# Delta rule: Gram products for the output norm, an unscaled copy of v, a new order on ScalarE, four heads in a round of TensorE's loop

**Profile.** The page is one execution under the profiler, slowest core; times in us unless marked ns, Lnnn a source line. Parts: engine busy times, 40 slices in busy tenths (PEclk is TensorE's granted clock), DMA queues, the critical chain, the costliest instruction groups (busy, mean ns, idle before and its releaser), DMA issues. The chain is left out here.

```text
span 2643.1 us, 96669 instructions
## 1 busy us (share of the span) xinstructions
PE 2301.5 (87%) x38362; PEld 1719.4 (65%) x38362; DVE 1664.2 (63%) x4410; ACT 1417.4 (54%) x3266; POOL 1168.1 (44%) x1478
## 2 busy tenths in 40 slices
PE   4969786699999999998999999899989999996696
PEld 2435464577777767777777777677777777775364
DVE  4673355476767667776777677676767766776512
ACT  1142213466656666665666666666656665664312
POOL 0002002455555556655565555555555655562100
PEclk9979898699999999999999999999999999997798
DMA  1054830000000000000000000000000000000100
GB/s 59 0 180 122 262 84 16 12 11 8 11 5 11 5 11 5 11 13 5 11 5 11 5 11 5 11 5 13 11 5 11 5 12 5 11 5 1 49 1 32
DMA packets 23886, 69.73 MB, mean 26 GB/s; under 512 B 6850, under 2 KB 16291, under 8 KB 19491
## 3 DMA queue, kind: packets, MB, share of 16 engines
q1 hardware_dynamic: 22690, 60.89, 7.6%
q0 software_dynamic: 768, 2.62, 0.3%
HBM read 58.78 MB, written 4.72 MB: 24 GB/s over the span
## 5 line engine op out<-in xcount | busy, mean ns | idle before, releaser
L1827 POOL TENSOR_TENSOR da_kqP<-da_kqP,da_dec 128x512 f32<-128x512 f32 x449 | 530.8, 1182 | 653.4 <-PE bank L1217 562.4
L1399 DVE SCALAR_TENSOR_TENSOR da_y<-bank,da_hc,da_y 128x511 f32<-128x511 f32 (+2 forms) x585 | 433.6, 741 | 12.0 <-ACT da_y L1621 5.0
L1172 PE MATMUL bank<-da_xs,da_w 128*128 128x512 f16 x1170 | 329.3, 393 | 0.0
L1448 DVE TENSOR_TENSOR da_AT<-bank,da_mask 128x128 f32<-128x128 f32 x385 | 112.1, 291 | 337.4 <-PE bank L1217 312.7
L1252 PE MATMUL bank<-da_MTs,da_Yf 64*64 64x32 f32 x6144 | 256.2, 222 | 75.5 <-ACT da_Yf L1674 61.1
L1830 POOL TENSOR_TENSOR da_kQ<-da_kQ,da_dec 128x256 f32<-128x256 f32 x449 | 306.5, 683 | 0.0
L1252 PEld LDWEIGHTS bank<-da_MTs,da_Yf 64*64 64x64 f32 x6144 | 221.2, 136 | 105.7 <-issue 95.9
L1674 ACT ACTIVATE da_Yf<-bank 128x128 f32<-128x128 f32 x384 | 107.8, 281 | 252.9 <-PE bank L1239 252.7
L1703 ACT ACTIVATE da_U<-bank 128x128 f32<-128x128 f32 x260 | 72.2, 278 | 293.1 <-PE bank L1279 289.6
L1239 PEld LDWEIGHTS bank<-da_M,da_AT 64*64 64x64 f32 x5120 | 177.7, 136 | 78.7 <-issue 55.6
L1239 PE MATMUL bank<-da_M,da_AT 64*64 64x32 f32 x5120 | 213.2, 224 | 0.0
(11 more groups left out here) (298 smaller groups left out, 4794.0 us busy)
## 6 DMA issues: line engine op xcount, KB each, us to landing
ex_wgu<-in_ex_wgu SPq DMA_DIRECT2D x16, 1408.0 KB
ex_wd<-in_ex_wd SPq DMA_DIRECT2D x16, 704.0 KB
da_w_raw<-in_da_w SPq DMA_DIRECT2D x17, 512.0 KB, 3.4
da_wo_raw<-in_da_wo SPq DMA_DIRECT2D x17, 128.0 KB, 2.2
x<-in_x SPq DMA_DIRECT2D x1, 2048.0 KB, 8.1
ex_tab<-ex_xh SPq DMA_DIRECT2D x1, 2048.0 KB, 10.3
ff_w_raw<-in_ff_w SPq DMA_DIRECT2D x1, 2048.0 KB, 9.3
out_x<-x SPq DMA_DIRECT2D x1, 2048.0 KB, 7.5
```

The lines of the kernel that those rows point to most:

```text
L1172: mm = mmul(out, w[:, pw, r, :], src[:, px, c, b * L:(b + 1) * L], start=i == 0 and (s >= 3 or c == 0), stop=i == 2 and (s >= 3 or c == KC ...
L1399: v.scalar_tensor_tensor(out=y[:, s, k:L], in0=pj[s][:, 0:L - k], scalar=hc[:, s * TAPS + 3 - k:s * TAPS + 4 - k], in1=y[:, s, k:L], op0=A ...
L1827: g.tensor_tensor(r, r, f[:, :, 0].unsqueeze(1).unsqueeze(3).to_broadcast([P, 2, nb, w_]), ALU.mult).then_inc(scaled, 1)
```

**Starting point.**

- time, median of 3 runs: 2661.71 us (2648.43 to 2666.66)
- the profiled execution: 2645.11 us, span 2643.1 us
- TensorE matmuls busy (PE): 2301.5 us, 87%
- VectorE busy (DVE): 1664.2 us, 63%
- ScalarE busy (ACT): 1417.4 us, 54%
- GpSimd busy (POOL): 1168.1 us, 44%

**Computes.**

```python
def step(S, inp):
    qt, kt, vt, gt, bt = inp
    S = S * jnp.exp(gt)[..., :, None]
    u = (vt - jnp.einsum('bhk,bhkv->bhv', kt, S)) * bt[..., None]
    S = S + kt[..., None] * u[..., None, :]
    ot = jnp.einsum('bhk,bhkv->bhv', qt, S)
    return (S, ot)
...
q = l2norm(q.reshape(B, T, H, D)) * D ** (-0.5)
k = l2norm(k.reshape(B, T, H, D))
...
o = kda_scan(q, k, v, g, beta)
go = (hidden_states @ Wga @ Wgb).reshape(B, T, H, D)
o = rmsnorm(o, o_norm_w) * jax.nn.sigmoid(go)
o = o.reshape(B, T, H * D) @ Wo
```

**Modification.** The output norm: ScalarE copies the output instead of squaring it, TensorE makes 32x32 Gram products of the copy, VectorE masks them with the identity and sums their rows. The copy of v: tiles 1 to 3 leave PSUM unscaled and in one instruction, before the roots are known, and the scale is applied when VectorE makes R; tile 0 is still scaled by ScalarE. The spread of MTs moves from the end of a pass to behind the first copy of Y in the next one, and the spread of AqS from there to behind the copy of the sixth Y of its own pass. TensorE turns v before the last level instead of after it, and its loop takes 16 passes in a body.

```diff
...
                     pe.wait_ge(kq_kept, n)
                 elif s == 3 and not isinstance(n, int):
-                    pe.wait_ge(v_kept, n + 1)
+                    pe.wait_ge(v_kept, 2 * n + 2)
                 elif s == 1 and not isinstance(n, int):
...
                 pe.wait_ge(silud[0], n + 1)
                 pe.wait_ge(silud[1], n + 1)
+                if not isinstance(n, int):
+                    pe.wait_ge(so_v, 2 * n - 1)
                 pe.sem_inc(tiles_begun, 1)
...
                     pe.wait_ge(r_made, 3 * n + i)
                 else:
-                    pe.wait_ge(v_kept, n + 1)
+                    pe.wait_ge(v_kept, 2 * n + 2)
                     pe.wait_ge(grownT, 7 * n + 7)
...
             def out_norm(n):
-                pe.wait_ge(osq_made, n + 1)
+                pe.wait_ge(os_made, n + 1)
+                if not isinstance(n, int):
+                    pe.wait_ge(tapped[1], 3 * n + 6)
+                pe.sem_inc(tiles_begun, 1)
                 for i in range(TB):
-                    mm = mmul(pO[:, i:i + 1], osq[:, i * P:(i + 1) * P], ones[:, :], start=True, stop=True)
+                    for c in range(4):
+                        t = slice(i * P + c * Q, i * P + (c + 1) * Q)
+                        at = (3 * TB + i) * Q
+                        mm = mmul(pG[c * Q:(c + 1) * Q, at:at + Q], os[:, t], os[:, t], start=True, stop=True)
                 mm.then_inc(so_mm, 1)
...
             turn_v(0)
             pair(0, 0, 0)
-            with pe.Fori(0, H // 2) as pair_of_heads:
-                for hb in range(2 * B):
-                    h, b = pair_of_heads * 2 + hb // B, hb % B
+            with pe.Fori(0, H // 4) as heads:
+                for hb in range(4 * B):
+                    h, b = heads * 4 + hb // B, hb % B
                     n, n1, b1, p, q = h * B + b, h * B + b + 1, (b + 1) % B, b % 2, (b + 1) % 2
...
                     level_zt(5, n, p)
                     out_mm(1, n, b, h)
+                    turn_v(n1)
                     level_y(6, n, p)
                     pair(0, n1, q)
                     level_zt(6, n, p)
-                    turn_v(n1)
                     turn_kq(n, p)
...
             def state_r(i, n, q):
                 dve.wait_ge(r_mm, 3 * n + i)
-                v.tensor_tensor(Rb[:, :], Vt[:, q, i, :], pR, ALU.subtract).then_inc(r_made, 1)
+                v.scalar_tensor_tensor(out=Rb[:, :], in0=Vt[:, q, i, :], scalar=rt[:, q, i:i + 1], in1=pR,
+                                       op0=ALU.mult, op1=ALU.subtract).then_inc(r_made, 1)
...
             def norm(n, q):
                 dve.wait_ge(so_mm, n + 1)
-                v.scalar_tensor_tensor(out=ca[:, 0, :], in0=pO[:, 0:TB], scalar=1.0 / DK, in1=st[:, q, 1, :],
+                v.tensor_tensor(ogram[:, :, :].rearrange("p i t -> p (i t)"), pG[:, 3 * TB * Q:4 * TB * Q], eye_all[:, :],
+                                ALU.mult).then_inc(so_v, 1)
+                dve.wait_ge(so_v, 2 * n + 1)
+                v.tensor_reduce(so[:, :], ogram[:, :, :], AX.X, ALU.add).then_inc(so_v, 1)
+                dve.wait_ge(so_v, 2 * n + 2)
+                v.scalar_tensor_tensor(out=ca[:, 0, :], in0=so[:, :], scalar=1.0 / DK, in1=st[:, q, 1, :],
                                        op0=ALU.mult, op1=ALU.add).then_inc(ca_v, 1)
...
             def roots(n, p):
                 act.wait_ge(stat_v, 4 * n + 1)
-                s_.activation(rt[:, 0, :], st[:, p, 0, :], ACT.Ln).then_inc(rooted, 1)
+                s_.activation(rt[:, 2, :], st[:, p, 0, :], ACT.Ln).then_inc(rooted, 1)
                 act.wait_ge(rooted, 2 * n + 1)
-                s_.activation(rt[:, 1, :], rt[:, 0, :], ACT.Exp, scale=0.5).then_inc(rooted, 1)
+                s_.activation(rt[:, p, :], rt[:, 2, :], ACT.Exp, scale=0.5).then_inc(rooted, 1)
             def keep_v(n, p):
+                act.wait_ge(v_turned, n + 1)
+                s_.activation(Vt[:, p, 1:TB, :], pp[0][:, P:].rearrange("p (i t) -> p i t", i=TB - 1),
+                              ACT.Identity).then_inc(v_kept, 1)
+
+            def scale_v(n, p):
                 act.wait_ge(rooted, 2 * n + 2)
-                act.wait_ge(v_turned, n + 1)
-                for i in range(TB):
-                    k = s_.activation(Vt[:, p, i, :], pp[0][:, i * P:(i + 1) * P], ACT.Identity,
-                                      scale=rt[:, 1, i:i + 1])
-                k.then_inc(v_kept, 1)
+                s_.activation(Vt[:, p, 0, :], pp[0][:, 0:P], ACT.Identity, scale=rt[:, p, 0:1]).then_inc(v_kept, 1)
...
             def spread_mt(n, p):
-                act.wait_ge(grownT, 7 * n + 7 + 6)
+                act.wait_ge(grownT, 7 * n + 7)
                 s_.activation(MT[0:HALF, p, :, 0:HALF], MTs[0:HALF, p, :, :], ACT.Identity).then_inc(mt_spread, 1)
                 s_.activation(MT[HALF:P, p, :, HALF:P], MTs[HALF:P, p, :, :], ACT.Identity).then_inc(mt_spread, 1)
             def spread_aq(n, p):
-                act.wait_ge(masked, 14 * n + 14)
+                act.wait_ge(masked, 14 * n + 14 + 12)
                 s_.activation(AqT[0:HALF, p, :, 0:HALF], AqS[0:HALF, p, :, :], ACT.Identity).then_inc(aq_spread, 1)
...
                 s_.activation(U[:, i % 2, :], pU, ACT.Identity).then_inc(u_kept, 1)
-            def square_out(n):
+            def keep_out(n):
                 act.wait_ge(og_made, n + 1)
-                s_.activation(osq[:, :], pO[:, :], ACT.Square).then_inc(osq_made, 1)
+                s_.activation(os[:, :], pO[:, :], ACT.Identity).then_inc(os_made, 1)
...
             s_.preload_act_table_set("natural_log_exp_and_others")
             begin_mt(0, 0)
+            keep_v(0, 0)
             roots(0, 0)
-            keep_v(0, 0)
+            scale_v(0, 0)
             with act.Fori(0, H) as h:
                 for b in range(B):
                     n, n1, b1, p, q = h * B + b, h * B + b + 1, (b + 1) % B, b % 2, (b + 1) % 2
                     h1 = h + 1 if b == B - 1 else h
                     keep_y(0, n)
+                    spread_mt(n, q)
                     keep_kq(n)
-                    spread_aq(n, q)
                     keep_u(0, n)
...
                     keep_y(4, n)
-                    square_out(n)
+                    keep_out(n)
                     silu(1, n1, q)
                     begin_kQ(n1, q)
                     tanh_gate(n1, q)
                     keep_y(5, n)
+                    spread_aq(n, p)
                     silu(2, n1, q)
                     if b1 == B - 1:
                         split_w(h + 1)
                     s_.preload_act_table_set("natural_log_exp_and_others")
                     norm(n)
+                    keep_v(n1, q)
                     keep_y(6, n)
                     begin_mt(n1, q)
-                    spread_mt(n, p)
                     roots(n1, q)
-                    keep_v(n1, q)
+                    scale_v(n1, q)
             n = H * B
+            spread_mt(n, 1)
             keep_kq(n)
-            spread_aq(n, 1)
             for i in range(TB):
                 keep_u(i, n)
-            square_out(n)
+            keep_out(n)
             norm(n)
```

More of the change, by code:

```diff
@@ L1037, in stage_delta @@
         st = m.sb("da_st", [P, 2, 5, TB])
-        rt = m.sb("da_rt", [P, 2, TB])
+        rt = m.sb("da_rt", [P, 3, TB])
         kqP = m.sb("da_kqP", [P, 2, 2, L])
@@ L1052, in stage_delta @@
         og = m.sb("da_og", [P, L])
-        osq = m.sb("da_osq", [P, L])
+        os = m.sb("da_os", [P, L])
         ca = m.sb("da_ca", [P, 3, TB])
+        ogram = m.sb("da_ogram", [P, TB, Q])
+        so = m.sb("da_so", [P, TB])
         pp, pa, pY, pG, pZT, pS, pO = banks[0:2], banks[2], banks[3], banks[4], banks[5], banks[6], banks[7]
@@ L1111, in stage_delta @@
         og_made = m.sem("da_og_made")
-        osq_made = m.sem("da_osq_made")
+        os_made = m.sem("da_os_made")
         so_mm = m.sem("da_so_mm")
+        so_v = m.sem("da_so_v")
         ca_v = m.sem("da_ca_v")
@@ L1117, in stage_delta @@
         acc_made = m.sem("da_acc_made")
-        CREDIT = {"DVE": ((grownT, 7), (masked, 14), (acc_made, 4)), "ACT": ((v_kept, 1), (mt_spread, 2))}
-        ZEROED = 12
+        CREDIT = {"DVE": ((grownT, 7), (masked, 14), (acc_made, 4)), "ACT": ((v_kept, 2), (aq_spread, 2))}
+        ZEROED = 13
         block = ctx.enter_context(nc.Block())
@@ L1831, in scale @@
                                 ALU.mult).then_inc(scaled, 1)
-            for t in (Vt[:, 1, :, :], AqS[:, 1, :, :], MT[:, :, :, :], AqT[:, :, :, :], kqP[:, 1, :, :], kQt[:, :, :], sg[:, 1, :],
+            for t in (Vt[:, 1, :, :], rt[:, :, :], MTs[:, 1, :, :], MT[:, :, :, :], AqT[:, :, :, :], kqP[:, 1, :, :], kQt[:, :, :], sg[:, 1, :],
                       dec[:, 1, :], wo[:, :]):
```

**Predicted.** The prediction took TensorE as nearly always the engine with work, over 64 passes of about 30 us, with short waits every pass. Savings 45 + 28 + 18 - 16 = 75 us gave 2587 us, range 2550 to 2640 us.

**Effect.** Slower: a run takes 6.4% more time than it did.

The changed kernel takes 2831.64 us in the median (2822.43 to 2834.2) against 2660.78 us of the kernel before: a ratio of 1.0644, with a 95% interval of 1.061 to 1.0677. It is 171 us slower where 75 us less was forecast.

What follows compares the result with a forecast made beforehand.

Steps and rivals of the forecast that it cites:

- the price of VectorE's part: VectorE's added product and sum, about 0.5 us, and the early copy of v: 0.25 us a pass, 16 us taken off.
- The way to the other side: VectorE's addition delays v's taps, silu, copy and last Y by 0.6 us a pass: 2700 us; over 1% slower has 0.06.
- The start of a pass: TensorE's matmuls wait 0.94 us for ScalarE's first Y; moving spreads and v copies saves 0.7 us a pass, 45 us.
- The output norm: TensorE's Gram products replace eight weight-loading matmuls for one column a time: 0.43 us less a pass, 28 us.
- The loop's turn: TensorE stands up to 2.9 and 1.7 us for issue once in eight passes; four turns fewer save 18 us.

**Why the prediction was wrong.**

The main cause of the measured outcome is one operand's place. The new norm sums the masked Gram products into SBUF, and the 4-element operation that scales the sum then reads both its operands from SBUF; before, one came from PSUM. While GpSimd runs a product that reads SBUF, this VectorE operation does not proceed; it is held. It takes 1.85 us in the mean instead of 0.16, and in all 37 passes from 500 to 1700 us it ends 0.01 to 0.03 us behind GpSimd's instruction. The delay moves VectorE so that its next 4-element product of two SBUF operands falls beside another GpSimd product, 1.20 us instead of 0.16; in the kernel before it had started 0.17 us ahead of that one, in the pass shown. That is 177 us of VectorE's time over 65 passes. With the sum in PSUM and nothing else different, both fall back to 0.16 us and the kernel from 2831.6 to 2631.6 us (1.0644 to 0.9927 of the kernel before, timed beside each); with that operand moved to SBUF in the kernel before, it goes from 2648.3 to 2914.5 us.

Step by step:

- **The step that failed: the price of VectorE's part.** For VectorE the prediction counted only "a product and a sum, about 0.5 us", and for this and the early copy of v it took off 16 us. The two do take 0.28 and 0.29 us. It put no price on the operation behind them, whose source had moved from PSUM to SBUF. The measured price of that is 200 us (191 by the ratios), from the pair of kernels that differ by this alone. The idle time of TensorE before the last level, which the early turn of v was to fill in part payment, is small in the kernel before: none in the matmuls' rows from 1000 to 1600 us, and 21 us in all 64 passes before the weight loads.
- **The way to the other side**, a slower kernel because VectorE is late and with it its taps of v, the silu and the last Y, was named rightly but sized at 0.6 us a pass and 38 us, without the hold, and given a chance of 0.06 for over 1% slower. In the trace of one pass the taps start 1.8 us later than they would behind an operation of 0.16 us, and the second hold comes on top.
- **The start of a pass, 45 us.** The forecast was that with the spreads and the copies of v out of the way, TensorE no longer waits for the first Y. That wait did go, from 19.9 us in 600 us of the kernel before to 3.3 us in the kernel with the sum in PSUM (its profiled execution was the longest of eight). The gain did not reach the end, as later waits grew: for the last Y from 4.6 to 8.2 us and for GpSimd's da_kQ from 3.5 to 9.1 us in the same 600 us. It is plainest between the kernel before with four heads alone and the changed kernel with the old norm put back, which differ by the new order alone (ScalarE's order, the early turn of v and its unscaled copy): in 1800 us it takes 47 us off the wait for the first Y (59.5 to 12.4) and puts 43 us on the one for GpSimd (12.9 to 55.9), and the kernel is 17 us slower (2648.1 against 2630.6 us). Between two kernels with the Gram norm, its sum in PSUM, and four heads, the new order saves 48 us (2631.6 against 2679.6 us).
- **The output norm, 28 us.** TensorE's part is near what was counted, 5.2 us for ten norms instead of 11.7 for eleven. In the changed kernel the Gram norm with its sum in PSUM is worth 17 us against the old norm (2631.6 against 2648.1 us). Put into the kernel before with four heads it costs 49 us (2679.6 against 2630.6 us); there the other 4-element product is held in some passes, 22 us of VectorE's time in all, and how much of the 49 us that makes was not measured.
- **The loop's turn, 18 us.** Four heads in TensorE's loop body, alone, measured 20 us (2630.6 against 2651.0 us), as forecast. In the changed kernel with the sum in PSUM they are worth 58 us (2631.6 against 2689.4 us). In 1800 us TensorE's waits with no visible cause sum to 31 us with four heads and 59 with two, among them stops of up to 1.5 us ahead of the norm's Gram products; what makes these, and the rest of the 58 us, stays open.

All parts with the hold taken out give 17 us (ratio 0.9927) where the sum said 75. The sum added terms that are not independent: the order has one sign with the old norm and the other with the Gram norm. That this comes from how VectorE, GpSimd and TensorE stand to each other in a pass is what the waits above suggest.

TensorE's granted clock went with the waiting: 0.97 from 500 to 2300 us before, 0.94 with the sum in PSUM, 0.90 in the changed kernel, 0.86 in the kernel before with the moved operand. VectorE's 177 us do not make up the whole 200 us, and a lower clock after TensorE stood still is the likely rest; that share was argued from these rows and not measured by itself, nor was how much of the 177 us reached the end.

**What to carry to other kernels.**

When a change gives a VectorE operation a second operand in SBUF while GpSimd is at work on SBUF, price it by GpSimd's instruction and not by its own size; here the small intermediate was better left in PSUM. A short VectorE operation whose mean is many times its minimum (1.85 us against 0.164 here) can be a wait that the page counts as busy; lay it beside GpSimd's instructions in the timeline. And where engines run fixed orders side by side, a part measured alone may have the other sign in company, so test the parts in the kernel that they are meant for.

**What the runs showed of the hardware.**

- VectorE's row sum, with one SBUF operand, took 0.29 us beside the same GpSimd product that held the two-operand operation for 2.03 us. The taps, with a PSUM operand, an SBUF operand and a scalar for each partition from SBUF, stay at 726 to 750 ns in all 585 executions: the scalar does not count as a second operand here.
- A held operation ended with GpSimd's instruction whenever it had started: 0.59 us long when it started 1.76 us into a product of 2.34 us, 2.03 us long when it started 0.35 us into one of 2.36.
- Which of the two came first decided it: the product of da_st and da_beta took 0.16 us where it started 0.17 us ahead of GpSimd's, and 1.46 us where it started 0.06 us behind. With the Gram norm in the old order, and no new SBUF pair, this was enough to hold the untouched operation in 12 of 40 passes (mean of all 498 ns instead of 164).
- Matmuls that the change does not touch ran slower in the mean: the f16 matmuls on da_fgs took 473 ns instead of 413 from 1000 to 1300 us, at a granted clock of 0.88 to 0.95 instead of 0.95 to 1.00.
